# Adjacency product with dropout and row normalisation: spreads two chunks ahead, another order for the last chunk, and the last rows in parts

## The diff under test

Spread step n + 2 is made at the end of chunk n, where step n + 1 was made in the middle of it; two steps precede the first chunk, so ScalarE's queue loads the second pieces of x and u as well, and VectorE drops the second piece right after its first turn. The fold of a finished group moves to the middle of the next group's first chunk. The last chunk is turned and loaded in the order of pieces; its first two quarters are contracted over all rows, and only the last two for each half alone. VectorE adds the second half's sums ahead of all row work, and the last eight tiles are finished in two parts of four.

```diff
         last_rstd = sem("last_rstd")
         last_centred = [sem(f"last_centred{i}") for i in range(2)]
         last_rows = [sem(f"last_rows{i}") for i in range(2)]
+
+        LAST_PARTS = ((0, TH, 0), (TH, TH + TH // 2, 2), (TH + TH // 2, TILES, 3))
         last_stored = [sem(f"last_stored{i}") for i in range(2)]
         const_step = sem("const_step")
         const_ready = sem("const_ready")
...
         PIECE_ORDER = ((0, 0), (1, 0), (0, 1), (1, 1), (2, 0), (3, 0), (2, 1), (3, 1))
 
         def turn_order(n):
-            return PIECE_ORDER if n == LC - 1 else HALF_ORDER if n >= LC - 2 else TURN_ORDER
+            return PIECE_ORDER if n >= LC - 1 else HALF_ORDER if n == LC - 2 else TURN_ORDER
 
         def turns(n, q, i):
 
...
             return h[:, b * 512:(b + 1) * 512].rearrange("p (n d) -> p n d", d=D)
 
         def store_last(eng, b):
-            eng.wait_ge(last_rows[b], 1)
+            eng.wait_ge(last_rows[b], b + 1)
             eng.dma_start(out_v[:, (G - 1) * HALVES + b, :], h[:, b * 512:(b + 1) * 512]).then_inc(last_stored[b], 16)
             eng.wait_ge(last_stored[b], 16)
 
...
                 sp.dma_start(adj_in[:, (n * HALVES + i) % RING, :, lo:lo + KC // 2],
                              adj_v[G - 1, i, :, :, k:k + KC // 2]).then_inc(piece_loaded[n - LC + 1][a * HALVES + i], 16)
 
-            for a in range(2):
-                for i in range(HALVES):
-                    if a == 0:
-                        wait_free((LC - 1) * HALVES + i)
-                    load_piece(LC - 1, a, i)
-            for i in range(HALVES):
-                wait_free(LC * HALVES + i)
+            for n in (LC - 1, LC):
                 for a in range(2):
-                    load_piece(LC, a, i)
+                    for i in range(HALVES):
+                        if a == 0:
+                            wait_free(n * HALVES + i)
+                        load_piece(n, a, i)
             store_last(sp, 1)
 
         @block.scalar
         def _(act):
             load_x(act, 0)
+            load_x(act, 1)
 
             def copy_spread(s):
 
...
 
             def copy_sums(g):
                 if g == G - 1:
-                    act.wait_ge(last_used, Q)
+                    act.wait_ge(quarter_used, LC * Q + E)
+                    act.wait_ge(last_used, E)
                 else:
                     act.wait_ge(quarter_used, (g + 1) * C * Q)
                 if g > 0:
...
                     nc.scalar.activation(dst, acc[q][:, :].rearrange("f (n r) -> f n r", r=B), COPY).then_inc(sums_copied, 1)
 
             copy_spread(0)
+            copy_spread(1)
             for g in range(G):
                 for c in range(C):
-                    if g * C + c + 1 < CHUNKS:
-                        copy_spread(g * C + c + 1)
-                copy_sums(g)
+                    if c == C - 1:
+                        copy_sums(g)
+                    if g * C + c + 2 < CHUNKS:
+                        copy_spread(g * C + c + 2)
             store_last(act, 0)
 
         @block.vector
...
             def chunk(g, c):
                 n = g * C + c
                 for turn_no, (q, i) in enumerate(turn_order(n)):
+                    if n == 0 and turn_no == 1:
+                        drop(1)
                     if turn_no == 3:
-                        if g == 0 and c + 1 < C:
-                            drop(c + 1)
+                        if g == 0 and c + 2 < C:
+                            drop(c + 2)
                         if g > 0 and c in (2, 3):
                             row_stats(g - 1, c - 2)
                         if g > 0 and c == 4:
                             aggregate_stats(g - 1)
                         if g > 0 and c == 5:
                             add_eps(g - 1)
-                    if turn_no == 5 and g > 0 and c == 1:
+                    if turn_no == 2 and g > 0 and c == 1:
                         add_residual(g - 1)
                     turn(n, q, i)
 
-            def last_rows_part(b):
-                tiles = range(b * TH, (b + 1) * TH)
-                for k in range(b + 1):
-                    dve.wait_ge(last_agg, b + k + 1)
-                    size = TH // (b + 1)
-                    cols = slice((b * TH + k * size) * D, (b * TH + (k + 1) * size) * D)
-                    nc.vector.scalar_tensor_tensor(out=h[:, cols], in0=acc[b + k + b][:, 0:size * D], scalar=1.0 / (1.0 - P_DROP),
-                                                   in1=h[:, cols], op0=ALU.mult, op1=ALU.add).then_inc(last_h, 1)
-                for k in range(b + 1):
-                    dve.wait_ge(last_h, b + k + 1)
-                    size = TH // (b + 1)
-                    for n in range(b * TH + k * size, b * TH + (k + 1) * size):
-                        nc.vector.bn_stats(out=stats[:, n, :], in_=h[:, n * D:(n + 1) * D]).then_inc(last_stats, 1)
-                dve.wait_ge(last_stats, (b + 1) * TH)
-                for n in tiles:
+            def last_rows_part(part):
+                lo, hi, bank = LAST_PARTS[part]
+                cols = slice(lo * D, hi * D)
+                dve.wait_ge(last_agg, part + 1)
+                nc.vector.scalar_tensor_tensor(out=h[:, cols], in0=acc[bank][:, 0:(hi - lo) * D], scalar=1.0 / (1.0 - P_DROP),
+                                               in1=h[:, cols], op0=ALU.mult, op1=ALU.add).then_inc(last_h, 1)
+                dve.wait_ge(last_h, part + 1)
+                for n in range(lo, hi):
+                    nc.vector.bn_stats(out=stats[:, n, :], in_=h[:, n * D:(n + 1) * D]).then_inc(last_stats, 1)
+                dve.wait_ge(last_stats, hi)
+                for n in range(lo, hi):
                     nc.vector.bn_aggr(out=mean_var[:, n, :], in_=stats[:, n, :]).then_inc(last_aggregated, 1)
-                dve.wait_ge(last_aggregated, (b + 1) * TH)
-                nc.vector.tensor_scalar(var_eps[:, b * TH:(b + 1) * TH], mean_var[:, b * TH:(b + 1) * TH, 1], EPS, None,
-                                        ALU.add).then_inc(last_var, 1)
+                dve.wait_ge(last_aggregated, hi)
+                nc.vector.tensor_scalar(var_eps[:, lo:hi], mean_var[:, lo:hi, 1], EPS, None, ALU.add).then_inc(last_var, 1)
+
+            def centre_last(b):
+                nc.vector.tensor_tensor(tiles_h(b), tiles_h(b), mean_var[:, b * TH:(b + 1) * TH, 0:1].broadcast_to([P, TH, D]),
+                                        ALU.subtract).then_inc(last_centred[b], 1)
 
             drop(0)
             for g in range(G):
                 for c in range(C):
                     if g * C + c < LC:
                         chunk(g, c)
-            for q, i in HALF_ORDER:
+            for q, i in turn_order(LC):
                 turn(LC, q, i)
-            dve.wait_ge(h_loaded, G * 16)
-            last_rows_part(0)
-
-            dve.wait_ge(last_used, HALVES * Q)
+
+            dve.wait_ge(last_used, HALVES * E)
             for q in range(Q):
                 dve.wait_ge(sums_copied, (G - 1) * Q + q + 1)
                 dst = sums[:, :].rearrange("f (n q r) -> f q n r", q=Q, r=B)[:, q, TH:TILES]
                 nc.vector.tensor_tensor(dst, spread[q][:, 0:COLS // 2].rearrange("f (n r) -> f n r", r=B), dst,
                                         ALU.add).then_inc(last_added, 1)
-            last_rows_part(1)
-            nc.vector.tensor_tensor(tiles_h(1), tiles_h(1), mean_var[:, TH:TILES, 0:1].broadcast_to([P, TH, D]),
-                                    ALU.subtract).then_inc(last_centred[1], 1)
+            dve.wait_ge(h_loaded, G * 16)
+            for part in range(len(LAST_PARTS)):
+                last_rows_part(part)
+            centre_last(0)
+            centre_last(1)
             dve.wait_ge(last_centred[1], 1)
-            dve.wait_ge(last_rstd, 2)
-            nc.vector.tensor_tensor(tiles_h(1), tiles_h(1),
-                                    rstd[:, TH:TILES].rearrange("p (n d) -> p n d", d=1).broadcast_to([P, TH, D]),
-                                    ALU.mult).then_inc(last_rows[1], 1)
+            for part in (1, 2):
+                lo, hi, _ = LAST_PARTS[part]
+                dve.wait_ge(last_rstd, part + 1)
+                rows = h[:, lo * D:hi * D].rearrange("p (n d) -> p n d", d=D)
+                nc.vector.tensor_tensor(rows, rows, rstd[:, lo:hi].rearrange("p (n d) -> p n d", d=1).broadcast_to([P, hi - lo, D]),
+                                        ALU.mult).then_inc(last_rows[1], 1)
 
         @block.tensor
         def _(pe):
...
                     for r in range(Q):
                         last = product(spread if i else acc, G - 1, C - 1, q, k, r, slice(0, COLS // 2),
                                        slice(i * COLS // 2, (i + 1) * COLS // 2),
-                                       i == 1 and q == 0 and k < 2, q == Q - 1 and k >= BLOCKS - 2)
+                                       i == 1 and q == E and k < 2, q == Q - 1 and k >= BLOCKS - 2)
                 last.then_inc(last_used, 1)
 
```

(53 more changed lines are left out.)

## What the kernel has to compute

```python
keep = (u >= 0.1).astype(x.dtype)            # x, u: (8192, 64) float32
agg = jnp.matmul(adj, x * keep / (1.0 - 0.1))    # adj: (8192, 8192) float32
y = x + agg
m = jnp.mean(y, axis=-1, keepdims=True)
v = jnp.var(y, axis=-1, keepdims=True)
out = (y - m) / jnp.sqrt(v + 1e-05)
```

## The kernel as it stood

| what | value |
|---|---|
| profiled execution, its own time | 720.09 us |
| its span | 717.9 us, mean granted TensorE clock 0.912 |
| TensorE, VectorE, ScalarE, GpSimd busy | 554.4, 594.5, 75.6, 44.8 us |
| moved | 278.02 MB, mean 387 GB/s |
| chain that ended last | DMA 65%, PE 14%, DVE 11%, issue 9% |
| a chunk's spread, TensorE; its copies, ScalarE | 1.14 us; 2.06 us |
| adds of the second half's sums, VectorE, four | 1.42 us |
| first rows on VectorE, from residual to the variance | 702.16 to 704.96 us |
| residual of four tiles; statistics of eight; aggregation of eight | 0.42; 1.10; 0.64 us |
| centring or scaling of eight tiles, VectorE; GpSimd | 0.69; 1.04 us |
| root of eight tiles, GpSimd | 1.66 and 2.01 us |
| last store: issue, end of span | 715.45, 717.9 us |

### Profiler output for the unedited kernel

One profiled execution on the slowest core, in us unless ns is written; L12 is line 12 of the kernel. 1 busy time (PEld: TensorE's weight loads), 2 busy tenths in 40 slices (PEclk: granted clock), 3 DMA queues, 4 the chain that ended last, 5 costly groups with the idle time before them and its releaser, 6 DMA issues.

```text
span 717.9 us, 18717 instructions
## 1 busy us (share of the span) xinstructions
PE 554.4 (77%) x8832; PEld 219.0 (31%) x8832; DVE 594.5 (83%) x412; ACT 75.6 (11%) x145; POOL 44.8 (6%) x50
## 2 busy tenths in 40 slices
PE   1097767888789889776889888687886987887984
PEld 0032222322234333222233423232322432332364
DVE  0588878889887989886889999886897898898974
ACT  0111011111021111100121100111111111110110
POOL 5000100000000000040000000031000000004003
PEclk9998989989899999998999989899898999998997
DMA  9999999999999999999999999999999999999960
GB/s 325 378 408 397 394 408 409 408 409 407 407 406 403 405 398 408 404 395 409 409 408 406 406 403 406 400 409 390 408 408 404 406 411 404 408 402 372 388 233 32
DMA packets 74269, 278.02 MB, mean 387 GB/s; under 512 B 1489, under 2 KB 2513, under 8 KB 74193
## 3 DMA queue, kind: packets, MB, share of 16 engines
q1 hardware_dynamic: 70864, 268.70, 94.8%
q0 software_dynamic: 2128, 7.34, 2.9%
q10 hardware_dynamic: 1200, 0.79, 0.4%
HBM read 274.73 MB, written 2.10 MB: 386 GB/s over the span
## 4 chain that ended last, share of the span: by engine, by line
DMA 65%; PE 14%; DVE 11%; issue 9%; POOL 1%; POOLq 0%; DVEq 0%; SPq 0%
DMA adj_in<-adj 65%; PE acc L338 12%; DVE adj_t L233 10%; PE spread L330 1%; PE spread L338 1%; POOLq L60 0%; PE spread L366 0%; PE acc L366 0%; POOL rstd L430 0%; DVEq L230 0%; DVE stats L285 0%; DVE stats L246 0%; POOL h L463 0%; POOL h L459 0%; DVE h L279 0%
## 5 line engine op out<-in xcount | busy, mean ns | idle before, releaser
L233 DVE STREAM_TRANSPOSE adj_t<-adj_in 128x2048 f32<-128x2048 f32 x256 | 569.3, 2281 | 98.1 <-DMA adj_in<-adj 81.3
L338 PE MATMUL acc<-adj_t,x_rep 32*64 32x512 f32 (+1 forms) x8192 | 496.9, 633 | 138.4 <-DVE adj_t L233 135.6
L338 PEld LDWEIGHTS acc<-adj_t,x_rep 32*64 32x64 f32 x8192 | 185.3, 143 | 444.7 <-issue 266.7
L193 ACT ACTIVATE x_rep<-spread 128x512 f32<-128x512 f32 x128 | 66.1, 603 | 589.2 <-PE spread L330 589.2
L330 PE MATMUL spread<-x_drop,sel 32*128 32x512 f32 x256 | 37.4, 655 | 15.9 <-DVE x_drop L218 15.9
L413 POOL TENSOR_TENSOR rstd<-var_eps,neg_half 128x16 f32<-128x16 f32 x3 | 8.8, 2931 | 533.7 <-DVE var_eps L255 533.7
L330 PEld LDWEIGHTS spread<-x_drop,sel 32*128 32x128 f32 x256 | 10.2, 186 | 41.0 <-issue 25.2
L218 DVE SCALAR_TENSOR_TENSOR x_drop<-x_drop,sums 128x512 f32<-128x512 f32 x8 | 5.2, 655 | 15.1 <-DMA x_drop<-u 15.1
L366 PEld LDWEIGHTS spread<-fold,sums 128*128 128x128 f32 x96 | 10.9, 192 | 2.4 <-issue 2.4
L204 ACT ACTIVATE sums<-acc 128x512 f32<-128x512 f32 x16 | 8.3, 603 | 30.8 <-PE acc L338 30.8
L366 PE MATMUL spread<-fold,sums 128*128 128x64 f32 x96 | 11.4, 276 | 0.0
(11 more groups left out here) (24 smaller groups left out, 26.2 us busy)
## 6 DMA issues: line engine op xcount, KB each, us to landing
adj_in<-adj SPq DMA_DIRECT2D x60, 4096.0 KB, 18.9
adj_in<-adj SPq DMA_DIRECT2D x8, 2048.0 KB, 18.4
h<-x POOLq DMA_DIRECT2D x4, 512.0 KB, 8.1
sums<-x POOLq DMA_DIRECT2D x7, 256.0 KB, 6.8
x_drop<-u POOLq DMA_DIRECT2D x7, 256.0 KB, 7.7
out<-h POOLq DMA_DIRECT2D x3, 512.0 KB, 8.9
sums<-x ACTq DMA_DIRECT2D x1, 256.0 KB, 2.7
x_drop<-u ACTq DMA_DIRECT2D x1, 256.0 KB, 13.9
```

Source lines behind the costliest of these rows:

```text
L193: nc.scalar.activation(x_rep[:, s % 2, q, :], spread[q][:, :], COPY).then_inc(spread_copied, 1)
L233: nc.vector.transpose(dst[:, i], src[:, q // E, q % E]).then_inc(turned, 1)
L338: return nc.tensor.matmul(bank[r][half * D:(half + 1) * D, dst_cols], x_rep[part, (g * C + c) % 2, kq, col:col + D], adj_t[part, q, k * CO ...
```

## On the chip

Change in run time: -0.19%.

The changed kernel takes 718.01 us (median of 22 runs, 716.97 to 720.18), the kernel before 719.37 us in the same rounds (22 runs). The ratio is 0.9981, with a 95% interval of 0.9973 to 0.9989: faster by 1.4 us, half of the 2.7 us that were forecast (718.94 to 716.2). The profiled execution of the change took 717.6 us (span 715.5), that of the kernel before 720.09 us (span 717.9). That pair is 2.5 us apart, more than the medians are, so one trace against one trace overstates the gain here.

The account below looks back on a forecast made before the run. Transfers were taken to bound the kernel for most of its time. The end was to win 4.2 us, about 3.0 left after the first rows' work, spread steps and start nothing: 716.2 us, range 713.9 to 719.3.

Parts of the forecast that it names:

- Transfers bound, so the spread steps are off the path and count nothing: Every chunk: moving 1.1 us of TensorE spread work two chunks ahead is off the path, given nothing.
- The last contraction ends 4.2 us sooner, 3.0 are left: End: last contraction near 701.6 instead of 705.8; first rows' work takes part back, leaving about 3.0 us.
- The start: no gap: Start: second u piece lands near 33 us, first slot is released near 43, just no gap in the stream.

Follow-up runs that it names:

- the spread part alone: Kernel before with spread steps two chunks ahead, second x and u pieces on ScalarE's queue, drop and fold moved, old end kept: 716.38 us, ratio 0.9953.
- the end part alone: The change with spread steps, their loads, drops and folds put back as in the kernel before: 718.16 us, ratio 0.9986 to the kernel before.
- the shifted kernel: Kernel before with 32 products of 64 columns added on TensorE at the start, their result overwritten: 717.79 us, ratio 0.9983.

## Review

### Why the forecast had the right sign and twice the size

**Main cause.** The gain comes from TensorE being less late at the end of the stream. In the kernel before, TensorE has no wait from 651.7 us to the standstill at 691.2, and still has to pass two spread steps there (the products that lay out a chunk's x), while at the ends of the four chunks before that it waits 3.2 to 4.7 us for turns. With nothing but the last three spread steps moved into those waits the kernel took 716.26 us against 719.01 (ratio 0.9956). The whole change took 718.01 us against 719.37 (0.9981): what else it contains takes about half of that gain back.

**"Transfers bound, so the spread steps are off the path and count nothing": this step failed.** It was read from a steady stretch (100 to 180 us at 408 GB/s), and there it holds. But in the last 45 us TensorE is later than the transfers, and a spread step of 1.1 us moved from a full stretch into an idle one counts. In the traces the chunk before the last was contracted at 682.4 us in the change and at about 684.6 before. Of these 2.2 us, 1.1 are the spread step, 0.7 an earlier start of the chunk ahead of it (651.00 against 651.70), and 0.9 a shorter time for the 512 records of the two chunks (29.94 us against 30.87; only the first of them ran at the lower clock, 128 records in 9.76 us before, 256 in 15.69 after); 0.45 goes off for a wait for a turn. With all of the spread part alone the kernel took 716.38 us, and with the last three steps alone 716.26, so the start, the queue change and the other spread steps are worth nothing that can be measured. These 2.8 us are more than the step's own 1.1. In the trace with the last three steps moved TensorE reached the end of that chunk 2.0 us sooner, its standstill in the last chunk was 1.82 us instead of 2.77, the granted clock behind it stayed at 1.00 instead of 0.50, and the last products ended 3.0 us sooner. How much of the time is the clock's was not isolated.

**"The last contraction ends 4.2 us sooner, 3.0 are left": the mechanism was there, but the term was mis-sized: the end part alone gave 1.1 us.** In the trace of the change the products ended at 701.83 (forecast 701.6), the first rows' variance at 706.59 (706.4), GpSimd's scaling of the first rows at 712.31 (712.4). VectorE's two last multiplications took 1.61 us where about 1.0 was put, and ended at 712.60 instead of 711.9, behind GpSimd's. The span fell by 2.4 us. But the 705.8 us that the forecast subtracted from held a standstill of 2.77 us, and after it a stretch at a granted clock of 0.50, which is the lower of the two levels, 1.2 GHz:

```profile
696.00:697.00 1.00, 1.00 (x32) 1.00 (x24) 1.00 (x1) 1.00 (x3) 0.00 (x0) 0.50 0.00 0
```

(the kernel before, busy times by engine, then clock, DMA share and GB/s). With the spread steps put back where they were and only the new end kept, the kernel took 718.16 us against 719.23 (ratio 0.9986). In the traces this is 1.9 us of span instead of 3.0: the last turn ended 0.6 us later (700.33 against 699.73), and VectorE's last multiplications took 0.6 us more than was put. Most of the step from 1.9 to 1.1 us is the choice of trace: the traced execution of the kernel before took 720.09 us, 0.9 more than the median of those rounds.

**The two parts win the same time.** Alone they give 2.9 and 1.1 us, together 1.4. In the traces the last products end 6.0 us behind the last turn in the kernel before (705.76 and 699.73), 2.6 us with only the last three spread steps moved (702.73 and 700.11), 2.05 us with only the new end, and 2.0 us in the change (701.83 and 699.80). Once TensorE is not late, the new end has 0.6 us left to win, while its price stays: the first rows can't be folded until all products are done. Their work on VectorE, 2.7 us, stands in line behind the adds (703.87 to 706.59 us in the change). With only the last spread steps moved it ran from 700.04 to 702.72, beside the last products. From the last add to the end the change needs 12.1 us (703.36 to 715.5), the kernel with the moved spread steps 10.4 (704.25 to 714.7); the adds are only 0.9 us sooner. These two traces account for 0.8 us of the 1.75 that separate the medians (718.01 and 716.26, not of the same rounds). The rest lies between the traced executions and their medians: that of the change took 0.4 us less than its median, that with the moved steps 0.7 us more. What makes these executions differ was not settled. A candidate is the clock: in the change TensorE waits 3.69 us for the turn of both halves, then runs at 0.50 in the last chunk's first quarters; in the traced execution it had caught up by the end. In the change with 32 products more at the start that wait was 4.76 us, and the products ended 3.9 us behind the last turn.

**The start: no gap, as forecast.** The second u piece was used at 29.6 us (forecast 33), the turn that frees the first slot ended at 39.6 (43), VectorE caught up, and no transfer was delayed: the last piece was used from 695.29 us on against 695.23.

**The standstill is a late fetch of instructions.** With 32 products, which are 128 instructions, added at the start of the kernel before, it moved by just 128 instructions, and the packet of the instruction queue moved with it (in three traces it had passed by 1.2 to 1.5 us ahead of the restart). These products alone made the kernel before 1.4 us faster (717.79 against 719.23, ratio 0.9983), and did nothing for the change (0.9991, interval to 1.0002), which has no such standstill. In the trace the time was not won in the standstills (2.70 us in two against 2.77 in one), but behind them, where the granted clock stayed at 1.00. The Trainium skill, "Runtime: NRT & Kernel Launch", section "Instruction fetch mechanics", states that instructions come in blocks of 16 KiB, or 256 instructions, and that the cost of a block is mostly hidden. The trace agrees on the size: 17,664 recorded TensorE instructions and 69 packets of 1.13 MB in all. It also shows a place where the cost is not hidden: products of half the columns use up a block in 3.7 us (128 records) instead of 7.1, while the last pieces still arrive. Whether the full queues are what delays the packet was not tested; the second standstill of the shifted kernel came when the data queue's share had fallen to 20.5%.

### What to carry to other kernels

Read the binding engine for each stretch: a kernel bound by transfers through its body can be bound by TensorE in its last tenth, as this one was, and there the cheapest gain is to move side work into waits that TensorE still has a chunk earlier. Before subtracting from an old time, look what it is made of; a standstill without a releaser is an accident of position, and another change may remove it as well, so that two gains do not add. Starting the last rows' work later in order to free TensorE paid here (1.1 us) while TensorE was late, and cost time once it was not (718.01 us against 716.38 with the spread part alone). The new row work with the old contraction was not run.

### What was not expected of the hardware

- TensorE stood still for 1.1 to 2.8 us between products, with all its data ready, around a 16 KB packet of instructions, and went on 1.2 us or more after the packet had passed. It happened only among products of 256 columns, in the four traces whose last chunk is contracted in the old way (from 691.2 us; from 689.5 and 694.7; from 690.0; from 689.6). The timelines name no other such stretch. All but the one at 694.7 us began while the last 2 MB pieces were still arriving, at 363 to 387 GB/s in that microsecond; that one began at 31 GB/s.
- 32 useless products at the start made a kernel 1.4 us faster by moving these fetches: two short standstills, with the granted clock at 1.00 throughout, took the place of a long one with 0.50 behind it in the traces. A difference of 0.2% in a kernel of this kind may be no more than that.
- Near the end TensorE's granted clock fell to 0.50 during waits of 3.69 and 4.76 us, and 0.5 to 1.1 us after the end of standstills of 1.92 and 2.77 us and of a wait of 2.28 us. It stayed at 1.00 after a standstill of 1.82 us and a wait of 2.69 us. So in these traces the length of the idle time alone does not tell whether the clock falls.
